# Who splits the probabilities in the second attention, and transposes that wait tile by tile

**Profile.** The page is one execution under the profiler, slowest core; times in us unless marked ns, Lnnn a source line. Parts: engine busy times, 40 slices in busy tenths (PEclk is TensorE's granted clock), DMA queues, the critical chain, the costliest instruction groups (busy, mean ns, idle before and its releaser), DMA issues. The chain is left out here.

```text
span 1098.5 us, 17194 instructions; the slowest of 8 cores (1091.2 to 1098.5 us)
## 1 busy us (share of the span) xinstructions
PE 954.8 (87%) x5806; PEld 415.5 (38%) x5806; DVE 803.0 (73%) x1389; ACT 681.6 (62%) x1170; POOL 562.0 (51%) x621
## 2 busy tenths in 40 slices
PE   5989899899899998999999999889967688888846
PEld 2434333333343333333333344343423245555522
DVE  4696678787878788888877555676357859888456
ACT  5856466666666666666666764455545268788923
POOL 4988433433533344334343464554634268787933
PEclk9999999999999999999999999999989779999967
DMA  8400100000000001000000000000000000000000
GB/s 237 131 1 1 30 1 1 9 21 1 1 21 10 1 1 30 1 1 1 1 1 1 1 1 1 1 1 1 1 1 1 0 1 2 1 1 1 2 0 10
DMA packets 20006, 14.57 MB, mean 13 GB/s; under 512 B 5040, under 2 KB 17232, under 8 KB 19920
## 3 DMA queue, kind: packets, MB, share of 16 engines
q1 hardware_dynamic: 19920, 13.48, 4.6%
HBM read 10.06 MB, written 0.26 MB: 9 GB/s over the span
## 5 line engine op out<-in xcount | busy, mean ns | idle before, releaser
L745 POOL TENSOR_TENSOR HL<-H,HH 128x512 f16<-128x512 f32 x256 | 301.0, 1178 | 377.4 <-ACT HH L715 375.0
L1595 DVE TENSOR_REDUCE MX<-PS 128x2 f32<-128x1024 f32 x128 | 155.8, 1217 | 13.6 <-PE PS L1577 13.6
L715 ACT CAST HH<-H 128x512 f16<-128x512 f32 x256 | 156.7, 612 | 14.3 <-DVE H L811 14.1
L708 ACT ACTIVATE SG<-PS 128x512 f32<-128x512 f32 x150 | 89.5, 597 | 110.2 <-PE PS L354 109.6
L1588 ACT ACTIVATE P<-PS 128x1024 f32<-128x1024 f32 x128 | 131.2, 1025 | 40.5 <-PE PS L1571 39.6
L803 DVE SCALAR_TENSOR_TENSOR SG<-SG,PS 128x512 f32<-128x512 f32 x150 | 102.8, 685 | 66.8 <-ACT SG L708 65.3
L1411 POOL TENSOR_TENSOR PL<-P,PH 128x512 f16<-128x512 f32 x112 | 133.5, 1217 | 35.0 <-ACT PH L1389 33.6
L811 DVE SCALAR_TENSOR_TENSOR H<-SG,PS 128x512 f32<-128x512 f32 x106 | 72.5, 684 | 94.1 <-PE PS L354 66.8
L705 ACT ACTIVATE SG<-PS 128x512 f32<-128x512 f32 x106 | 63.0, 594 | 79.6 <-PE PS L354 79.1
L815 DVE TENSOR_TENSOR H<-SG,PS 128x512 f32<-128x512 f32 x150 | 103.0, 687 | 5.2
L352 PE MATMUL PS<-XTH,WG 128*128 128x512 f16 x256 | 99.0, 387 | 8.3 <-issue 3.9
(11 more groups left out here) (255 smaller groups left out, 1872.8 us busy)
## 6 DMA issues: line engine op xcount, KB each, us to landing
WST<-in_L_ffn_Wg SPq DMA_DIRECT2D x8, 256.0 KB, 5.4
WST<-in_L_ffn_Wu SPq DMA_DIRECT2D x8, 256.0 KB, 5.6
WST<-in_L_ffn_Wd SPq DMA_DIRECT2D x8, 256.0 KB, 6.8
KR<-KQ SPq DMA_DIRECT2D x48, 32.0 KB, 1.9
QA<-KQ SPq DMA_DIRECT2D x48, 32.0 KB, 1.9
X<-in_L_attn_x SPq DMA_DIRECT2D x4, 256.0 KB, 7.5
RMD<-in_L_ffn_down_proj SPq DMA_DIRECT2D x1, 512.0 KB, 8.3
RWQ<-in_L_attn_Wq SPq DMA_DIRECT2D x1, 256.0 KB, 4.2
```

Of the source, the lines that this page charges most:

```text
L708: nc.scalar.activation(SG[:, n % 2, :], PS[:, ffn_bank(n, 0), :], ACT.Tanh, scale=0.5)\
L715: nc.scalar.copy(HH[:, m % 4, :], H32[:, m % 4, :]).then_inc(s["hi"], 1)
L745: nc.gpsimd.tensor_tensor(HL[:, m % 4, :], H32[:, m % 4, :], HH[:, m % 4, :], ALU.subtract).then_inc(s["h"], 1)
L1595: nc.vector.reduce_max(MX0[:, u % 2, i, 2 * pair:2 * pair + 2], PS[:, M0_BANK:M0_BANK + 2, :], AX.X)\
```

**Old kernel.**

- median of 3: 1101.35 us (1101.33 to 1112.54)
- profiled execution: 1100.5 us, span of its slowest core 1098.5 us
- spans of the 8 cores: 1091.2 to 1098.5 us
- PE / DVE / ACT / POOL busy over the span: 87% / 73% / 62% / 51%
- second attention: from the first PH at 886.6 us to the last evict of a head (OS) at 1048.7 us

**Reference program.**

```python
xn = layer_norm(x, norm_w, norm_b)
q = xn @ Wq                      # 8 heads of 64
kv = xn @ Wkv                    # one k and one v for all heads
k, v = (kv[..., :64], kv[..., 64:])
sim = jnp.einsum('bhid,bjd->bhij', q * SCALE, k)
attn = jax.nn.softmax(sim, axis=-1)
out = jnp.einsum('bhij,bjd->bhid', attn, v)
out = layer_norm(out.reshape(b, n, 512) @ Wo, out_norm_w, out_norm_b)
```

**Patch.** ScalarE makes PH in every step of the first seven heads; in each eighth step of these VectorE makes only PL. In the last head two steps of three are as before on ScalarE and GpSimd, and the third (step % 3 == 2: five steps) is all VectorE's. A norm's transposes wait for one tile of XN each instead of all four.

```diff
         def norm_transpose(pe, p, g, bank):
 
-            norm_xn_wait(pe, p, g)
             if nf(p, g):
                 pe.wait_ge(chain(p).sem["xt"], nf(p, g))
             for i in range(TG):
+                pe.wait_ge(chain(p).sem["xn"], nf(p, g) * TG + i + 1)
                 last = nc.tensor.transpose(PS[:, bank, i * P:(i + 1) * P], chain(p).xn[:, i, :], ID32[:, :])
...
-        def on_act(st):
-            return st % 8 != 7
+        def kind(step):
+
+            if step >= (HEADS - 1) * USTEPS:
+                return "pool" if step % 3 != 2 else "dve"
+            return "pool" if step % 8 != 7 else "sub"
+
+        def made(step, *kinds):
+
+            return sum(kind(t) in kinds for t in range(step + 1))
...
# att1_pe, before the scores of step n
-                        if on_act((n - 2) % USTEPS):
-                            pe.wait_ge(s["pha"], by_act_of(n - 2))
+                        if kind(n - 2) != "dve":
+                            pe.wait_ge(s["pha"], made(n - 2, "pool", "sub"))
                         else:
                             pe.wait_ge(s["p32"], n - 1)
...
# att1_act, after P32
-                    if on_act(st):
+                    if kind(n) != "dve":
...
# att1_dve
-                if split and not on_act(split[1]):
+                if split and kind(n - SPLIT_LAG) == "dve":
                     step, t = n - SPLIT_LAG, split[1]
                     v.wait_ge(s["p32"], step + 1)
...
                     nc.vector.tensor_copy(PH[:, t % RP, :], P32[:, t % 4, :]).then_inc(s["phv"], 1)
                 if maximum_at(n - 1):
                     maximum_dve(v, s, *maximum_at(n - 1))
-                if split and not on_act(split[1]):
-                    v.wait_ge(s["phv"], step // 8 + 1)
+                if split and kind(n - SPLIT_LAG) != "pool":
+                    step, t = n - SPLIT_LAG, split[1]
+                    high_wait(v, s, step)
+                    if step >= RP:
+                        v.wait_ge(s["av"], step - RP + 1)
                     nc.vector.tensor_tensor(PL[:, t % RP, :], P32[:, t % 4, :], PH[:, t % RP, :],
                                             ALU.subtract).then_inc(s["plv"], 1)
```

More of the change, by code:

```diff
@@ L316, in norm_apply @@
                                         m.rs[:, i:i + 1], ALU.subtract, ALU.mult).then_inc(m.sem["xn"], 1)
-        def norm_xn_wait(v, p, g):
-            v.wait_ge(chain(p).sem["xn"], (nf(p, g) + 1) * TG)
         def norm_transpose(pe, p, g, bank):
-            norm_xn_wait(pe, p, g)
             if nf(p, g):
@@ L1212, in query_at, with high_wait, split_wait @@
             return uu + 2 if EARLY <= uu + 2 < HEADS else None
-        def on_act(st):
-            return st % 8 != 7
-        def by_act_of(step):
-            return 7 * (step // 8) + min(step % 8 + 1, 7)
+        def kind(step):
[4 more added lines that the diff above has]
+            return sum(kind(t) in kinds for t in range(step + 1))
+        def high_wait(eng, s, step):
+            if kind(step) == "dve":
+                eng.wait_ge(s["phv"], made(step, "dve"))
+            else:
+                eng.wait_ge(s["pha"], made(step, "pool", "sub"))
+        def split_wait(eng, s, step):
+            if kind(step) == "pool":
+                eng.wait_ge(s["plp"], made(step, "pool"))
+            else:
+                eng.wait_ge(s["plv"], made(step, "sub", "dve"))
         def att1_ready(eng):
@@ L1326, in att1_pe @@
                     step = n - AVLAG
[L1327 to L1330, removed]
+                    split_wait(pe, s, step)
                     if vst == 0 and vu:
@@ L1378, in att1_act @@
                     if n >= 4:
[L1380 to L1383, removed]
+                        split_wait(a, s, n - 4)
                     nc.scalar.activation(P32[:, st % 4, :], PS[:, S_BANK + st % 2, :], ACT.Exp,
                                          scale=SCALE1).then_inc(s["p32"], 1)
-                    if on_act(st):
+                    if kind(n) != "dve":
                         if n >= RP:
@@ L1406, in att1_pool @@
                 st = n % USTEPS
-                if on_act(st):
-                    pool.wait_ge(s["pha"], by_act_of(n))
+                if kind(n) == "pool":
+                    high_wait(pool, s, n)
                     if n >= RP:
```

**Predicted.** In the second attention it took no engine as far from full, with VectorE's queue holding most waits together while maxima run. From 1101.35 us, 6 + 3.5 + 1.6 = 11 us gave 1090.5 us, range 1085.5 to 1096.5 us.

**Effect.** Change in run time: -0.59%.

The changed kernel takes 1095.60 us (median of 20 runs) where the kernel before, also in 20 runs, takes 1101.24 us. The ratio is 0.9941, with an interval of 0.992 to 0.9962: 0.59%, or 6.5 us, faster. Ratios and intervals here leave out the slow runs that both kernels have, in which the cores of a die show a lower clock and take longer, so they differ a little from the quotient of the medians. The forecast was 1090.5 us, 11 us faster, within 1085.5 to 1096.5 us: the measured time lies inside, near the upper end. The profiled execution took 1093.93 us, and its eight cores have spans of 1088.6 to 1091.9 us, where before they had 1091.2 to 1098.5 us.

What follows compares the result with a forecast made beforehand.

Steps and rivals of the forecast that it cites:

- The seven heads: Second attention, first seven heads: 14 copies leave VectorE (12.2 us), activations come to ScalarE; half the copies' time counted, about 6 us.
- The feared loss: First seven heads: VectorE's eighth subtraction waits for ScalarE's second activation, maxima queue behind; 8.5 us lost, kernel at 1104.8 us.
- The last head: Second attention's last head: GpSimd goes from 14 subtractions to 11, VectorE takes them on idle time; 3.5 us saved.
- The transposes: First and last norm: three of four transposes run under the scaling, 0.8 us each time, 1.6 us together.

**Why the prediction was right in its direction and too large.**

The forecast was 1090.5 us, between 1085.5 and 1096.5 us; 1095.60 us were measured. The range holds it with 0.9 us to spare, while the gain is 6.5 us of the 11 forecast. Stretches of the kernel are given below as the median over the eight cores of one profiled execution; "the stretch behind the attention" runs from ScalarE's eviction of the last head's output to the end of the kernel.

**The main cause of the gain.** It is VectorE's queue in the first seven heads of the second attention. Before, in each eighth step VectorE made the fp16 copy of the probabilities and then the subtraction, in between the maxima that TensorE waits for. The change gave the copy to ScalarE, and the seven heads fell from 144.0 to 138.1 us. With only that copy put back on VectorE, into a tile that nobody reads, they took 143.5 us again, and the kernel's ratio to the kernel before was 0.9981 (0.997 to 0.9991) instead of 0.9941: 4.4 of the 6.5 us timed. That this is less than the 5.35 us of the stage fits the stretch behind the attention, which took 1.15 us less in that run on unchanged code. Some 2.2 us were timed with the transposes alone changed, ratio 0.998 (0.9969 to 0.999); the trace shows only 0.66 us of them, and the mean span of a core fell by 0.5 us there while that of the slowest core fell by 1.9. Why the slowest core gained more stays open.

**The seven heads, 6 us forecast, 5.9 us measured: the engine was right, the size was largely luck.** The forecast took half of the copies' 12.2 us, on the ground that ScalarE and TensorE had little slack; no row gave the half. The copy's own time is only part of what VectorE got back. The copy also had to wait for ScalarE's fp32 result, 6.3 us in sum in the run with the copy put back, and VectorE's subtraction went from 1449 to 682 ns in the median of these heads. The timelines of VectorE and GpSimd show why the subtraction shrank. Before (core 2), the copy pushed the subtraction onto GpSimd's next one:

```profile
999.64 0.77 DVE L1430 CAST PH<-P 128x512 f16<-128x512 f32 x1
1000.34 0.68 DVE L1259 TENSOR_REDUCE MX<-PS 128x1 f32<-128x512 f32 x1
1000.94 1.45 DVE L1435 TENSOR_TENSOR PL<-P,PH 128x512 f16<-128x512 f32 x1
```

```profile
1000.68 3.83 POOL L1411 TENSOR_TENSOR PL<-P,PH 128x512 f16<-128x512 f32 x3 [0.55 <-ACT PH L1389]
```

After, at the same place of the same head, it falls mostly into the gap that GpSimd has in this step, and takes less than half as long:

```profile
995.45 0.68 DVE L1446 TENSOR_TENSOR PL<-P,PH 128x512 f16<-128x512 f32 x1
```

```profile
995.89 7.95 POOL L1419 TENSOR_TENSOR PL<-P,PH 128x512 f16<-128x512 f32 x7 [0.55 <-ACT PH L1397]
```

VectorE's work in these heads fell by more than the 5.9 us that the time fell: 14 x 0.87 us of copies alone are 12.2 us. Part of the rest went into waits: those of the query copies for ScalarE grew from 9.3 to 13.0 us, and those of the maxima for TensorE from 8.9 to 13.4 us. In a window of 20 us of these heads TensorE and ScalarE are now busy 18.4 and 18.3 us and VectorE 16.1. By these shares the two are the next limits, which no run tried. The feared loss, that the subtraction would wait for ScalarE's second exponential and hold the maxima, did not come: on core 2 none of the 14 subtractions shows a wait for ScalarE, and with the copy put back and ScalarE's added work kept, the seven heads took 143.5 us against 144.0 before.

**The last head, 3.5 us forecast, 0.2 us measured: this step failed.** It said that GpSimd drops three subtractions (3.6 us) and that VectorE takes them "on idle time". With the last head's rule alone put back, the kernel took 1095.2 us, the same within the intervals, and the last head 19.27 us instead of 19.21; so only 0.06 of the 0.2 us is the rule's. The queue of subtractions at the head's end did shrink, from 3.57 to 2.65 us. Three things took the gain.

- VectorE's idle share was an average over the head, and its queue runs in order. The work that ends head 6, the last but one (reciprocal, sum and product, lines L1469 to L1474 below) stands in it ahead of the split of the last head's eighth step, which is the copy at 1031.07 and the subtraction at 1032.48 us. ScalarE cannot write its ring of four before that split, and waited 1.75 us. With that work moved behind the last split, this wait was gone and the last head took 18.36 us. VectorE, ScalarE and GpSimd of the changed kernel, core 2:

```profile
1027.85 0.69 DVE L1446 TENSOR_TENSOR PL<-P,PH 128x512 f16<-128x512 f32 x1
1028.46 0.17 DVE L1469 RECIPROCAL RC<-OS 128x4 f32<-128x4 f32 x1
1028.55 1.29 DVE L1470 TENSOR_TENSOR OT<-OS 128x256 f32<-128x256 f32 x1
1029.88 1.27 DVE L1474 TENSOR_TENSOR AO<-OT,RC 128x256 f32<-128x256 f32 x1
1031.07 1.38 DVE L1438 CAST PH<-P 128x512 f16<-128x512 f32 x1
1032.48 1.53 DVE L1446 TENSOR_TENSOR PL<-P,PH 128x512 f16<-128x512 f32 x1
1033.93 0.41 DVE L1438 CAST PH<-P 128x512 f16<-128x512 f32 x1
1034.38 0.69 DVE L1446 TENSOR_TENSOR PL<-P,PH 128x512 f16<-128x512 f32 x1
```

```profile
1034.10 0.60 ACT L1392 ACTIVATE P<-PS 128x512 f32<-128x512 f32 x1 [1.75 <-DVE PL L1446]
```

```profile
1027.96 5.50 POOL L1419 TENSOR_TENSOR PL<-P,PH 128x512 f16<-128x512 f32 x4 [0.43 <-ACT PH L1397]
1035.26 2.27 POOL L1419 TENSOR_TENSOR PL<-P,PH 128x512 f16<-128x512 f32 x2 [1.80 <-ACT PH L1397]
```

- The forecast priced GpSimd's subtraction at its old 1.216 us and put VectorE's share at nothing; its copy and subtraction had means of 0.87 + 1.21 us in the kernel before. In the run with that work moved, where they work side by side most of the time, they take 1.38 + 1.62 us and 1.36 us. The same copy took 0.41 us and the same subtraction 0.69 us where GpSimd stood still (1033.93 and 1034.38 us above). With the stall gone, the pace is 2.96 us for three steps, no better than the 0.96 us a step of the kernel before.
- An activation fewer on ScalarE does not save its 0.48 us of pace: the next step starts 0.84 us after it instead of 0.96, as ScalarE then waits 0.21 us for TensorE's scores. Three of these are worth some 0.4 us, by this estimate.

The Trainium skill says in SBUF — State Buffer, section "SBUF: two separate sides", that VectorE and GpSimd share one pair of ports, which one of them holds for a whole instruction while the other is blocked, and that a VectorE copy in a two-port mode or a VectorE instruction with two inputs in SBUF contends for it. The traces agree in kind: it is the copy (0.41 to 1.38 us) and the subtraction of two SBUF tiles (0.69 to 1.62 us) that grow beside GpSimd, while the maxima, which read PSUM, keep 0.68 us. They do not show a full exclusion: one after the other the four instructions of three steps would take 0.41 + 0.69 + 2 x 1.13 = 3.36 us, with 1.13 us for GpSimd's from its run of seven in 7.95 us, and in the run with head 6's end moved they took 2.96 us. Here the measured time decides.

**The transposes, 1.6 us forecast, 0.66 us measured: the term was mis-sized.** It counted two norms with 0.8 us each. At the last one, the time from the first scaling of a tile to the start of the transposed tiles' low part (fp16 rest) on VectorE fell from 2.96 to 2.30 us. At the first norm nothing came: TensorE turns its tiles earlier, but the casts of the transposed tiles stand in the queues of ScalarE and VectorE behind weight casts that wait for a transfer, and from the first scaling to the low part it is 3.73 us before and 3.72 after (core 2). The changed kernel has the 0.66 us there too (1053.88 to 1056.18 us on core 2), yet its stretch behind the attention does not show them: it takes 50.35 us against 50.20 before, while with the transposes alone it takes 49.55. Part of this is TensorE's granted clock. It had fallen to 0.50 (1.2 GHz) at about 1045 us, behind a window of 4 us with TensorE busy 0.94 us, and stayed there over the 7.9 us in which TensorE idles ahead of the transposes. The windows of core 2 over TensorE's next work, in the changed kernel and then with the transposes alone (the clock is the third number from the end):

```profile
1057.00:1061.00 4.00, 4.00 (x21) 1.61 (x22) 2.73 (x19) 2.18 (x3) 1.79 (x9) 0.50 0.00 0
1061.00:1065.00 4.00, 4.00 (x21) 1.85 (x20) 1.89 (x3) 2.23 (x4) 0.51 (x3) 0.89 0.02 4
```

```profile
1060.00:1064.00 4.00, 4.00 (x22) 1.66 (x23) 2.73 (x19) 2.18 (x3) 1.78 (x9) 0.52 0.00 0
1064.00:1068.00 4.00, 4.00 (x23) 1.83 (x22) 2.31 (x4) 2.64 (x4) 0.52 (x3) 1.00 0.02 4
```

Taking 0.50 and 1.00 as the two levels, the full clock (2.4 GHz) came back (1.00 - 0.89) / 0.50 x 4 + 0.02 / 0.50 x 4 = 1.0 us later in the changed kernel, at half speed 0.5 us of work, as much as the difference of this stretch on core 2 (49.61 and 49.10 us). What sets the moment of its return was not tried. With the copy put back, which leaves this stretch's code as it is in the changed kernel, it took 49.20 us: a saving of 0.66 us just ahead can be lost in what this stretch varies by itself.

**What to carry to other kernels.**

An engine with 6 of 20 us busy is not 14 us of free time: read where in its in-order queue the new work would stand, what comes ahead of it, and who waits for it through a ring. Where VectorE and GpSimd both work on SBUF tiles, price a move between them with the durations that each has while the other runs, and look for the gap of one in which the other's instruction is cheap. When one engine's queue is relieved, expect less than the work taken away: 12 us of copies gave 6 us, and two other engines were then busy over 18 of 20 us.

**What the runs showed of the hardware.**

One and the same VectorE instruction, a 128x512 subtraction of two SBUF tiles into fp16, takes 0.67 us at the least and 1.67 us at the most, and the long ones stand beside GpSimd's subtractions; the 128x512 copy from fp32 to fp16 takes 0.41 to 1.38 us. GpSimd's own subtraction suffers less: 1.13 us in a long row in the seven heads, 1.36 us beside VectorE's splits. From the same code, the stretch behind the attention took 50.28 us on core 0 of the changed kernel and 49.20 us with the copy put back. TensorE's granted clock was 0.80 from 20 to 24 us after the eviction in the first, and 0.52 from 16 to 20 us and then 1.00 in the second. So full speed came back some 1.8 us later in the first, which at half speed is 0.9 us of work (an estimate from these shares).
